# Layer 1's attention: two TensorE products moved in front of the maxima products

### What does this kernel compute?

```python
def _L1_attn_ref(x, Wq, bq, Wk, bk, Wv, bv, Wo, bo):
    ...                                   # q, k, v; rotary embedding; k and v repeated 4 times
    qk = jnp.einsum('bhtd,bhsd->bhts', xq, xk)
    qk = jnp.where(causal[None, None], qk, -jnp.inf)
    attn = jax.nn.softmax(qk, axis=-1) * N_EMBED ** (-0.5)
    o = jnp.einsum('bhts,bhsd->bhtd', attn, xv)
    o = o.transpose(0, 2, 1, 3).reshape(B, T, N_EMBED)
    return o @ Wo + bo
```

### What was edited?

In each step the product with V moves from behind the maxima products that follow the first scores to in front of them, and the sums move from behind the maxima products that follow the second scores to in front of those. The order among scores and maxima products, and with it the ring, stays; no other engine's program changes.

```diff
                 for s in range(NS):
                     scores(s, 0)
+                    if s >= LAG:
+                        values(s - LAG)
                     for n in plan.tops_after[s, 0]:
                         top_product(n)
+                    scores(s, 1)
                     if s >= LAG:
-                        values(s - LAG)
-                    scores(s, 1)
+                        sums(s - LAG)
                     for n in plan.tops_after[s, 1]:
                         top_product(n)
-                    if s >= LAG:
-                        sums(s - LAG)
```

### Where does the old version spend its time?

One profiled execution on the slowest core, in us unless ns is written; L12 is line 12 of the kernel. 1 busy time (PEld: TensorE's weight loads), 2 busy tenths in 40 slices (PEclk: granted clock), 3 DMA queues, 4 the chain that ended last, 5 costly groups with the idle time before them and its releaser, 6 DMA issues. The chain is left out here.

```text
span 2756.7 us, 42246 instructions
## 1 busy us (share of the span) xinstructions
PE 2448.6 (89%) x16082; PEld 1256.9 (46%) x16082; DVE 1743.5 (63%) x2574; ACT 1189.1 (43%) x1549; POOL 1644.7 (60%) x711
## 2 busy tenths in 40 slices
PE   8899999999999999867599999999595788888888
PEld 3344444444444444325477777777352222222244
DVE  5777767766677677139554444444366878776567
ACT  1105555555555555624133333333221465665633
POOL 1006999988899989841155665656126277875333
PEclk9999999999999999989799999999797899999999
DMA  6513435334444343553499999999621000000032
GB/s 222 188 55 84 101 81 127 81 87 94 112 109 99 81 96 66 115 159 118 130 251 245 252 241 251 248 246 242 192 98 39 28 9 5 9 5 13 14 111 85
DMA packets 160680, 330.08 MB, mean 120 GB/s; under 512 B 19728, under 2 KB 72592, under 8 KB 151056
## 3 DMA queue, kind: packets, MB, share of 16 engines
q0 software_dynamic: 39696, 145.77, 24.8%
q1 hardware_dynamic: 120832, 182.17, 20.4%
HBM read 180.30 MB, written 79.17 MB: 94 GB/s over the span
## 5 line engine op out<-in xcount | busy, mean ns | idle before, releaser
L677 DVE TENSOR_REDUCE at_top<-at_pair 128x2 f32<-128x1024 f32 x512 | 622.1, 1220 | 270.3 <-PE at_pair L511 270.1
L369 POOL TENSOR_TENSOR at_acc<-at_acc,at_prob 128x2048 f32<-128x2048 f32 x155 | 720.3, 4647 | 100.8 <-DMA at_prob<-at_prob 75.1
L615 ACT ACTIVATE at_prob<-at_pair 128x1024 f32<-128x1024 f32 x512 | 522.9, 1025 | 490.8 <-PE at_pair L533 470.8
L533 PE MATMUL at_pair<-at_q,at_k 64*128 64x512 f32 x2048 | 417.9, 488 | 0.0
L1007 DVE TENSOR_REDUCE at_top<-at_pair 128x2 f32<-128x1024 f32 (+3 forms) x320 | 330.5, 1059 | 110.9 <-PE at_pair L897 57.2
L983 ACT ACTIVATE at_prob<-at_pair 128x1024 f32<-128x1024 f32 (+3 forms) x320 | 280.5, 895 | 218.1 <-PE at_pair L884 118.2
L511 PE MATMUL at_pair<-at_k,at_q 64*128 64x512 f32 x2048 | 342.0, 415 | 12.6 <-issue 9.0
L1541 PE MATMUL ex_ps_g<-ex_xeT,ex_gu 128*128 128x256 f32 x1536 | 343.5, 380 | 0.0
L1511 POOL DMA_INDIRECT mid_x2sum<-ex_y,ex_to x128 | 206.4, 1613 | 209.1 <-issue 167.5
L1541 PEld LDWEIGHTS ex_ps_g<-ex_xeT,ex_gu 128*128 128x128 f32 x1536 | 288.1, 191 | 36.8
L547 PE MATMUL at_ps_v<-at_prob,v 128*32 128x512 f32 x2048 | 274.3, 608 | 2.5 <-ACT at_both L621 2.5
(11 more groups left out here) (238 smaller groups left out, 3189.3 us busy)
## 6 DMA issues: line engine op xcount, KB each, us to landing
at_prob<-at_prob POOLq DMA_DIRECT2D x65, 1024.0 KB, 7.4
ex_gu<-in_gate_up SPq DMA_DIRECT2D x64, 768.0 KB, 6.3
mid_qk<-at_k SPq DMA_DIRECT2D x64, 256.0 KB
ex_dn<-in_down SPq DMA_DIRECT2D x64, 256.0 KB, 4.4
at_k<-mid_qk SPq DMA_DIRECT2D x8, 1024.0 KB, 8.1
at_q<-mid_qk SPq DMA_DIRECT2D x32, 256.0 KB, 6.3
at_q<-mid_qk SPq DMA_DIRECT2D x128, 64.0 KB, 5.6
mid_ctx<-at_ctx SPq DMA_DIRECT2D x32, 256.0 KB, 2.3
```

Source lines behind the costliest of these rows:

```text
L369: pool.tensor_tensor(acc[u % 2][:], acc[u % 2][:], prob[s % NP][:], ALU.add).then_inc(pool_done, 1)
L533: mm = pe.matmul(to[:, r, :], k[g % 2][p][at, kt * P:(kt + 1) * P], q[u % 3][p][o][at, :], start=False, stop=(o == 1))
L615: act.activation(prob[s % NP][:, 2 * p:2 * p + 2, :], bank("score", 2 * s + p)[:], ACT.Exp, scale=D ** -0.5).then_inc(exp_done, 1)
L677: dve.reduce_max(top[u % 2][:, 2 * p:2 * p + 2, j, part], bank("top", n)[:], AX).then_inc(top_done, 1)
```

### What were the times without the change?

| | us |
|---|---|
| median of 3 runs (2760.46 to 2765.03) | 2762.95 |
| profiled execution | 2758.39 |
| its span | 2756.7 |
| span: TensorE busy (PE) | 2448.6 (89%) |
| span: VectorE busy (DVE) | 1743.5 (63%) |
| span: ScalarE busy (ACT) | 1189.1 (43%) |
| 2300 to 2450 us (150): PE busy | 131.66 |
| 2300 to 2450 us: DVE busy | 120.26 |
| 2300 to 2450 us: ACT busy | 98.28 |
| 2300 to 2450 us: POOL (GpSimd) busy | 122.06 |

### Did it help?

Change in run time: +1.2%.

| | before | after |
|---|---|---|
| median, us (4 runs each) | 2762.49 | 2798.14 |
| range, us | 2760.46 to 2765.03 | 2792.24 to 2803.58 |
| span of the profiled execution, us | 2756.7 | 2790.4 |

The ratio is 1.0125, with a 95% interval of 1.011 to 1.014. The time lies 10 us above the top of the predicted range.

What follows compares the result with a forecast made beforehand. The prediction took TensorE's in-order queue with three PSUM buffers as the bound in layer 1's causal attention. It took 20 us off and put some 25 us on the scores: 5 us slower, 2768 us, range 2745 to 2788.

Steps and rivals of the forecast that it cites:

- The PSUM ring: In layer 1's causal attention, every score or maxima product needs the buffer, of three, of the operation three places earlier.
- the two kinds of waits: TensorE idles 31.4 us before maxima products, 18.5 on an exponential, and 28.4 us before scores, 18.5 on a maximum.
- Up to about 20 us come back: Before maxima products, V and sums fill the waits for exponentials; up to about 20 of 31.4 us return.
- Put some 25 us on the scores: Maxima start up to 1.06 us later, so scores wait longer: some 25 us added, 15 us of it over 73 steps.
- A step with V and without sums: Loop through score, exponential, maxima product and V goes from 2.8 to 3.0 us, about 0.2 us more, over 73 steps.
- a step with both fillers: A step with V and sums is bound by TensorE's own work, about 3.1 us in either order.
- the direction: Whole kernel: slower, by 5 us, with a chance of 0.47; faster had 0.29, within 0.2% had 0.24.
- long waits, such as 2.98 us behind a reciprocal, stay: VectorE is the busier, 297.9 against 259.3 us, so TensorE's long waits behind a maximum, such as 2.98 us, stay.

### Why was the prediction wrong?

**The main cause.** The change put V and the sums on the wrong side of the maxima products. TensorE takes its products in order. Work that stands behind a maxima product and in front of the score that reuses its buffer runs while VectorE takes the maximum; work that stands in front of the maxima product does not. By the order of the two programs, 182 of the 320 score products take over the buffer of one of the loop's maxima products; before, 4 of them had neither V nor sums between the two, and after, 49. In front of those 49 TensorE waited 47.7 us for a maximum, of 57.7 us in front of all scores (20.0 us before). TensorE's waits for a maximum rose from 36.4 to 82.3 us in this stage (+45.9), its waits for an exponential fell from 24.5 to 1.8 us (-22.7), and the waits for the negated maxima rose from 9.2 to 14.6 us. Together with small ones that makes 27.6 us more idle time, and the matmuls' busy time grew by another 6.5 us (425.5 to 431.9). The sum, 34 us, is the growth of the stage from 498 to 532 us, and the whole kernel took 35.7 us more.

**That it is the maximum was tested, not only read.** With every maximum cut to half of its keys in both orders, so that one of 512 columns took 0.69 us instead of 1.22, the new order cost 12.8 us instead of 35.7, and the idle time of TensorE in the two orders differed by 1.6 us instead of 27.6. Shorter maxima also unload VectorE as a whole (368.9 to 236.3 us busy in the stage), so this test by itself does not part a late maximum from a crowded VectorE; the waits in front of the 49 scores, and the split by what VectorE did, further below, do.

**The PSUM ring and the two kinds of waits: right.** The prediction said that maxima products wait for exponentials, scores for maxima, and that the change trades one for the other. The trace shows just this trade. The page "PSUM — Partial Sum Buffer" of the Trainium skill, in "Engine vs sequencer instructions", says that matmuls start and complete in program order; by that rule V cannot pass a score that waits. The trace agrees: a V product whose inputs were two steps old started 0.40 us behind a score that had waited 3.73 us.

**"Up to about 20 us come back": right in size.** 22.7 us of waits for exponentials went away.

**"Put some 25 us on the scores": the step that failed.** The prediction took each step for a loop of its own. A step with V and without sums was to go from 2.8 to 3.0 us, 0.2 us more, or 15 us over 73 steps, which entered the sum as some 25 us; a step with both fillers was to stay at about 3.1 us, bound by TensorE's own work. Measured from each step's first score to the next one's, the 72 steps without sums went from 2.64 to 3.20 us, 0.57 us more and 40.7 us in all. The 85 steps with sums went from 3.47 to 3.40 us, 6.2 us less in all; that they would not lose was right for the change as a whole. The term that was mis-sized is the loss of a step without sums, nearly three times what was reckoned: it is in these steps that V was the work that hid the maximum. By kind of wait, the idle time in front of scores grew by 40.3 us (29.8 to 70.1), and TensorE waited some 8 us more for other maxima in front of maxima products and transposes.

Nor does each step stand for itself. Moving the sums alone made the kernel 24.1 us slower, and moving V only in steps with sums 12.2 us; of the 21 and 10 us by which the stage grew, 18.1 and 7.3 us lie in the steps without sums. The prediction forecast the direction, with a chance of 0.47, but as a small remainder of two terms, 20 us off and 25 us on.

**Where the long VectorE work comes in.** The prediction said that long waits, such as 2.98 us behind a reciprocal, stay. They grew: three waits of 2.98 us became 3.73 us. All of TensorE's waits for a maximum can be split by what VectorE did just before that maximum. Where VectorE itself had been idle, waiting for the maxima product, they rose from 1.2 to 28.7 us; where its unbroken work held a reciprocal, from 22.0 to 33.7 us; where it held other work, mostly maxima, from 13.2 to 19.8 us. So the larger part of the growth is maxima products that came too late, and a smaller part is VectorE's backlog, left with less TensorE work to cover it.

**The clock: a term that was missing.** After a wait of 3.73 us a product with V of 512 columns took 1.94 us at a granted clock of 0.50, the lower of the two levels (1.2 instead of 2.4 GHz); the next one, after TensorE had worked without a pause, took 1.07 us at 1.00. Not every long wait ends so: in the kernel before, V took 1.93 us at 0.50 after one wait of 2.98 us (at 2244 us) and 1.07 us at 1.00 after another (at 2341 us). In the stage the clock stood at the lower level for 50.4 us of 498 before and for 67.6 us of 532 after, and the busy time of the same matmuls grew by 6.5 us. With every maximum cut to half it was 3.4 us of 458 in the old order and 34.2 us of 472 in the new one, and busy time grew by 12.4 us. The page "TensorE: Matmul & The Clock Gate" of the Trainium skill, in "What's actually happening", says that the slow level is the default and that activity lifts it; the trace agrees, with 1.94 us right after the wait and 1.07 us after the work that followed it.

**What stays open.** The parts do not add up: V alone in front cost 39.4 us, the sums alone 24.1 us, both together 35.7 us (35, 21 and 34 us in the stage). With V in front the waits for a maximum are 79.1 us, and the sums raise them only to 82.3 us. That one wait per step hides the other is a reading of these numbers and was not tried by itself. Why some long waits lower the granted clock and others do not is open too.

### What carries over to other kernels?

When an in-order engine feeds two others through a shared ring of buffers, look at what stands between each producer and the instruction that takes over its buffer: that is the work in which the consumer's time is hidden. Here the filler belonged behind the product with the slower consumer (a maximum of 1.22 us against an exponential of 1.02 us), and moving it in front of a wait that it fills can open a longer one elsewhere. Count for every buffer what is left in between in the new order, across the borders of steps: here 49 scores were left with nothing, which a loop of one average step did not show.

### What did the runs show of the hardware that was not expected?

Idle time on TensorE can be paid twice: the wait, and then slower matmuls. With every maximum cut to half of its keys the two orders had nearly the same idle time in the stage (54.7 and 56.3 us), but one granted 1.00 of the clock and the other 0.96, and with that went 12.4 us of busy time. The waits differ in length. The old order has 46 waits of maxima products for exponentials, the longest of 0.7 us, and 7 of scores for maxima, the longest of 1.6 us; the new one has 36 of scores for maxima, the longest of 2.7 us. In the new order the granted clock fell to the lower level eight times in the stage, each time within 1.3 us of the end of a wait of 1.5 to 2.75 us; in the old order it fell once. That long waits cost more clock than short ones of the same total is a reading of these two runs, not a test.
